# A gated attention and expert kernel: row tile and parameters in one transfer, context in one, new order of the normalisations, the exponential's table loaded behind the scaled context

## The chip, the cores and the metric

The kernel is one program that runs on all 8 cores of one Trainium2 chip, each core on its own share of the data, without any exchange between them. A core has a matrix engine (PE, also TensorE), a vector engine (DVE, VectorE), a scalar engine for table functions and scaled copies (ACT, ScalarE), a general engine (POOL, GpSimd) and a queue engine (SP, SyncE) that here only issues transfers. Sixteen DMA engines per core move the data. The metric is the device time in microseconds of the slowest core, as a median over runs.

## The reference

`x` has 4 x 256 rows of 128 numbers, the context 4 x 512 rows of 128. What is computed, cut to what matters:

```
x  = x + tanh(g_xattn) * xattn(layernorm(x), ctx)
x  = x + tanh(g_ffn)   * moe(layernorm(x))

xattn(x, context):
  xn = layer_norm(x, ln_g, ln_b);  cn = layer_norm(context, cln_g, cln_b)
  q  = (xn @ Wq) in 16 heads of 64, times 64 ** -0.5
  k, v = halves of cn @ Wkv            # one head of keys and values for all
  out  = softmax(q k^T) v  -> @ Wo
  out += (silu(gate) * h) @ Wff2       # h, gate = halves of xn @ Wff1

moe(x): 8 experts in 4 groups, 2 groups and then 4 experts chosen by
  sigmoid scores plus a bias, weights normalised and times 2.5; a shared expert
```

## The kernel before

**Tiling.** Core c takes 128 rows of `x` (one tile, its rows on the 128 partitions) and the 512 context rows of their batch, as four tiles (`JT` = 4, and `CT` = 2 is half of them). All weights go to every core. The heads are worked in pairs, 8 units; the exponentials of a unit come in two chunks.

**Order.** Nothing schedules the work: each engine has its own list, written out by hand, and semaphores tie the lists together. SP issues the loads in the order context (two halves, `ld_c[0]` and `ld_c[1]`), `wq`, `wf1`, `wof2`, `wgus`, `wd`, `wds` (lines 186 to 195). ScalarE issues the row tile `xs` (`ld_x`) and the parameters `pars` (`ld_p`): layer norm vectors, gates, the routing bias and the key and value weights (lines 475 and 476).

**The opening.** PE runs 14 matmuls on zeros (`WARMUPS`). VectorE computes statistics and moments of the tiles (`statistics`, `moments`), ScalarE the square roots (`std`, lines 516 to 520), VectorE the reciprocals (`inverses`). `NORMS` says in which order: first half of the context, row tile, second half. ScalarE scales the first half of the context into `zc` with the helper `nmr` (minus mean over deviation; line 524), VectorE the row tile into `zx` and the second half into `zc` (`normalised`). PE transposes `zx` (line 385), then the first and the second half of the context (`transpose_ctx`, line 261). ScalarE then scales and shifts the transposes into `xnT` (line 528) and the first half of `cnT` (line 531), VectorE the second half of `cnT` (line 647).

**What follows.** PE projects the queries in three batches (`QBATCH`: pairs 0 to 1, 2 to 4, 5 to 7; `project_queries`), the first behind `wq` and `xnT`, then the keys and the values. ScalarE copies the queries' high halves in 16 bits (`query_highs`, line 483), then the keys (`ka`, line 535), then takes the tanh of the gates (`tg`, line 536), then the values (`vm`, line 538). VectorE makes the low halves (`query_lows`, line 656), the low half of the keys (`kb`) and the maxima of the scores (`mx`, line 664). A function of ScalarE needs its table: the program has one load ahead of the square roots (line 513) and one ahead of the tanh (line 536), whose table serves the exponentials too. Behind this come the attention units, the output projection, and the routed experts.

Of the kernel before, what the change touches and what calls it, by code (L numbers as in the profile page):

```python
# [5 lines left out]
P = 128  # L6
# [3 lines left out]
ALU = mybir.AluOpType  # L10
# [6 lines left out]

def flamingo_gated_moe(nc, x, ctx_in, par, wq_d, wf1_d, wof2_d, wgus_d, wd_d, wds_d, out, dims):

    J, H, DH, FF, E, I = dims["J"], dims["H"], dims["DH"], dims["FF"], dims["E"], dims["I"]  # L20
    DIM = x.shape[1]
    NG, TKG, TOPK, ROUTE_SCALE = 4, 2, 4, 2.5
    EPG = E // NG
    assert x.shape[0] == P and DIM == P and 2 * DH == P and 2 * I == P and J % (2 * P) == 0
    EPS = 1e-5
    SM_SCALE = DH ** -0.5
    JT = J // P
# [15 lines left out]
    C_V = C_K + 2 * DH  # L43
    NORMS = [slice(0, CT), slice(JT, JT + 1), slice(CT, JT)]
    C_SHARED = 2 * E * I
# [4 lines left out]
    with ExitStack() as stack:  # L50
        def sb(name, shape, dt=F32):
            return stack.enter_context(nc.sbuf_tensor(name, shape, dt))

        def sem(name):
            return stack.enter_context(nc.semaphore(name))
# [18 lines left out]

        xs = sb("xs", [P, DIM])
        cs = sb("cs", [P, JT, DIM])
        pars = sb("pars", [P, par.shape[1]])
        wq = sb("wq", [P, H * DH])
# [60 lines left out]

        ld_c = [sem("ld_c0"), sem("ld_c1")]  # L140
        ld_x, ld_p, ld_q, ld_f = sem("ld_x"), sem("ld_p"), sem("ld_q"), sem("ld_f")
        ld_o, ld_g, ld_d = sem("ld_o"), sem("ld_g"), sem("ld_d")
# [40 lines left out]
        @block.sync  # L183
        def _(sp):

            c_t = ctx_in.rearrange("(p t) d -> p t d", t=JT)
            for half in range(2):
                ts = slice(half * CT, (half + 1) * CT)
                sp.dma_start(cs[:, ts, :], c_t[:, ts, :]).then_inc(ld_c[half], 16)  # L189
            sp.dma_start(wq[:, :], wq_d).then_inc(ld_q, 16)  # L190
            sp.dma_start(wf1[:, :], wf1_d).then_inc(ld_f, 16)
            sp.dma_start(wof2[:, :, :], wof2_d.rearrange("p (k d) -> p k d", d=DIM)).then_inc(ld_o, 16)
            sp.dma_start(wgus[:, :], wgus_d).then_inc(ld_g, 16)
            sp.dma_start(wd[:, :, :], wd_d.rearrange("p (k d) -> p k d", d=DIM)).then_inc(ld_d, 16)
# [43 lines left out]
        def _(pe):  # L238
# [150 lines left out]

            pe.wait_ge(ld_p, 16)  # L390
            pe.wait_ge(cnT_act, 1)
# [82 lines left out]
        def _(act):  # L474
            act.dma_start(xs[:, :], x).then_inc(ld_x, 16)
            act.dma_start(pars[:, :], par).then_inc(ld_p, 16)

# [36 lines left out]
            for i, ts in enumerate(NORMS):  # L514
                act.wait_ge(var_ready, i + 1)
                if i == 1:

                    nc.scalar.activation(std[:, ts], mv[:, ts, 1], ACT.Sqrt, bias=eps[:, 1:2], scale=1.0 + EPS).then_inc(std_ready, 1)
                else:
                    nc.scalar.activation(std[:, ts], mv[:, ts, 1], ACT.Sqrt, bias=eps[:, 0:1]).then_inc(std_ready, 1)  # L520

            act.wait_ge(nmr_ready, 1)
            for t in range(CT):
                last = nc.scalar.activation(zc[:, t, :], cs[:, t, :], ACT.Identity, bias=nmr[:, t:t + 1], scale=rstd[:, t:t + 1])
            last.then_inc(zc_ready, 1)
            act.wait_ge(ld_p, 16)
            act.wait_ge(xT_done, 1)
# [3 lines left out]
            nc.scalar.activation(cnT[:, 0:CT * P], b_ctx[0][:, 0:CT * P], ACT.Identity,  # L531
                                 bias=pars[:, C_CLN_B:C_CLN_B + 1], scale=pars[:, C_CLN_G:C_CLN_G + 1]).then_inc(cnT_act, 1)
            query_highs(0)
            act.wait_ge(k_done, 1)
# [49 lines left out]
        def _(dve):  # L584
# [39 lines left out]

            dve.wait_ge(ld_c[0], 16)
            stats_c0 = statistics(0)
            dve.wait_ge(ld_x, 16)
            stats_x = statistics(1)
            dve.wait_ge(chain, stats_c0)
            moments(0)  # L630
            dve.wait_ge(chain, stats_x)
            moments(1)
            dve.wait_ge(ld_c[1], 16)
            stats_c1 = statistics(2)
            inverses(0)
            dve.wait_ge(chain, stats_c1)
            moments(2)

            dve.wait_ge(rstd_ready, 1)
            nc.vector.scalar_tensor_tensor(nmr[:, :], mv[:, 0:CT, 0], -1.0, rstd[:, 0:CT], ALU.mult, ALU.mult).then_inc(nmr_ready, 1)  # L640
            inverses(1)
            normalised(1).then_inc(zx_ready, 1)
            inverses(2)
            normalised(2).then_inc(zc2_ready, 1)
            dve.wait_ge(ld_p, 16)
            dve.wait_ge(cT_done, 2)
# [182 lines left out]
```

## Time and profile before

| | before |
|---|---|
| median of 3 runs (lowest to highest) | 56.98 us (56.79 to 57.41) |
| profiled execution: span of the slowest core (core 6) | 54.8 us |
| spans of the 8 cores | 53.6 to 54.8 us |
| PE / VectorE / ScalarE / GpSimd busy, share of the span | 81% / 72% / 68% / 34% |
| chain that ended last: VectorE / PE / DMA | 44% / 23% / 14% |
| DMA packets, bytes | 1685, 3.49 MB |

The profiled execution's own time is its span, 54.8 us, and what lies around the span makes up the rest to the times of the runs. Busy shares are means over the whole span. The chain follows the work that ended last back from the end: at each step to what released it.

### The profile page before, as it was taken

To read this page: it belongs to the slowest core of one execution; us is meant where nothing else is said; L and a number is where in the kernel's file an instruction comes from. 1 tells how busy PE (TensorE), PEld (TensorE's weight loads), DVE (VectorE), ACT (ScalarE), POOL (GpSimd) and SP (SyncE) were. 2 spreads that over 40 slices of the span, in tenths; PEclk is the share of its full clock that TensorE was granted. 3 is DMA by queue.
4 is the path that set the end of the run, shared out by engine and by line. 5 is a ranking of instruction groups with operands and counts; after the bars stand their busy time and mean duration, and the time that the engine had idled before them with its cause. 6 is when DMAs were issued, how large, how long until landed. Compare 5 with 4: busy or idle time off the path is not lost.

```text
span 54.8 us, 1054 instructions; the slowest of 8 cores (53.6 to 54.8 us)
## 1 busy us (share of the span) xinstructions
PE 44.6 (81%) x357; PEld 29.4 (54%) x357; DVE 39.2 (72%) x102; ACT 37.5 (68%) x83; POOL 18.4 (34%) x29
## 2 busy tenths in 40 slices
PE   3999263989999999579797979999699969966920
PEld 1323043977676775175554638787698354414800
DVE  3014853299999989999999999989942716898220
ACT  0723293799999999969898998986392089944200
POOL 4700000000008596986676778806200000050000
PEclk9999999999999999999999999999999999999999
DMA  0499899999333000000000000000000000000001
GB/s 0 141 92 131 260 320 244 297 346 330 142 72 72 0 0 12 0 0 0 0 0 12 0 12 0 0 0 0 0 0 0 0 0 12 0 0 0 0 0 48
DMA packets 1685, 3.49 MB, mean 64 GB/s; under 512 B 208, under 2 KB 1040, under 8 KB 1680
## 3 DMA queue, kind: packets, MB, share of 16 engines
q1 hardware_dynamic: 1392, 3.25, 22.1%
q10 hardware_dynamic: 288, 0.17, 1.4%
q8 instruction: 3, 0.05, 0.4%
q14 instruction: 2, 0.02, 0.1%
HBM read 3.16 MB, written 0.07 MB: 59 GB/s over the span
## 4 chain that ended last, share of the span: by engine, by line
DVE 44%; PE 23%; DMA 14%; issue 9%; ACT 3%; SPq 1%; DVEq 0%
DVE mx L664 15%; PE ps L240 14%; DMA wq<-in_wq 14%; DVE on L674 9%; DVE qa L656 4%; DVE osum L673 3%; DVE osum L671 3%; PE ps L354 2%; PE ps L337 2%; SPq L189 1%; PE ps L455 1%; ACT qa L483 1%; PE ps L340 1%; DVE kb L686 1%; DVE rden L672 1%
## 5 line engine op out<-in xcount | busy, mean ns | idle before, releaser
L230 POOL TENSOR_TENSOR pl<-p,ph 128x512 f16<-128x512 f32 x14 | 16.1, 1156 | 20.1 <-ACT ph L502 20.1
L664 DVE TENSOR_REDUCE mx<-ps 128x2 f16<-128x1024 f32 x8 | 9.7, 1215 | 0.3 <-PE ps L240 0.2
L500 ACT ACTIVATE p<-ps 128x512 f32<-128x512 f32 x16 | 9.6, 598 | 0.2
L240 PE MATMUL ps<-warm 128*16 128x512 f16 x28 | 8.3, 455 | 0.9 <-POOL warm L209 0.9
L502 ACT ACTIVATE ph<-ps 128x512 f16<-128x512 f32 x15 | 9.0, 601 | 0.0
L674 DVE TENSOR_TENSOR on<-osum,rden 128x128 f32<-128x128 f32 x8 | 7.7, 961 | 0.3
L305 PE MATMUL ps<-qb,kb 65*128 65x256 f16 x32 | 6.1, 272 | 0.2 <-ACT qb L488 0.2
L340 PE MATMUL ps<-vm,ph 128*128 128x129 f16 x60 | 6.3, 221 | 0.0
L294 PE MATMUL ps<-qa,ka 128*128 128x256 f16 x32 | 6.1, 273 | 0.0
L342 PE MATMUL ps<-vm,pl 128*128 128x65 f16 x60 | 6.1, 193 | 0.0
L240 PEld LDWEIGHTS ps<-warm 128*16 128x16 f16 x28 | 2.7, 103 | 5.5 <-issue 2.8
L340 PEld LDWEIGHTS ps<-vm,ph 128*128 128x128 f16 x60 | 5.4, 98 | 0.0
L342 PEld LDWEIGHTS ps<-vm,pl 128*128 128x128 f16 x60 | 5.3, 98 | 0.0
L240 PE MATMUL ps<-ka,qa 128*128 128x512 f16 x16 | 4.8, 383 | 0.1
L354 PE MATMUL ps<-ident,on 128*128 128x128 f32 x8 | 2.6, 325 | 2.5 <-DVE on L674 2.5
L493 ACT ACTIVATE oT<-ps 128x128 f32<-128x128 f32 x8 | 2.2, 275 | 3.4 <-PE ps L354 3.4
L656 DVE TENSOR_TENSOR qa<-ps,qa 64x384 f16<-64x384 f32 (+1 forms) x6 | 3.1, 512 | 1.8 <-ACT qa L483 1.7
L235 POOL TENSOR_TENSOR h<-sg,us 128x256 f32<-128x256 f32 x1 | 0.7, 723 | 9.4 <-ACT sg L572 9.4
L294 PEld LDWEIGHTS ps<-qa,ka 128*128 128x128 f16 x32 | 2.7, 98 | 1.7
L483 ACT ACTIVATE qa<-ps 64x384 f16<-64x384 f32 (+1 forms) x6 | 2.7, 447 | 1.3 <-PE ps L240 1.2
L305 PEld LDWEIGHTS ps<-qb,kb 65*128 65x128 f16 x32 | 2.9, 98 | 1.1 <-issue 0.5
L354 PEld LDWEIGHTS ps<-ident,on 128*128 128x128 f32 x8 | 1.1, 138 | 4.2 <-DVE on L674 4.1
(118 smaller groups left out, 76.3 us busy)
## 6 DMA issues: line engine op xcount, KB each, us to landing
wof<-in_wof SPq DMA_DIRECT2D x1, 768.0 KB, 10.0
wgus<-in_wgus SPq DMA_DIRECT2D x1, 580.0 KB, 11.4
wq<-in_wq SPq DMA_DIRECT2D x1, 512.0 KB, 7.4
wf<-in_wf SPq DMA_DIRECT2D x1, 512.0 KB, 8.2
cs<-in_ctx SPq DMA_DIRECT2D x2, 128.0 KB, 3.8
wd<-in_wd SPq DMA_DIRECT2D x1, 256.0 KB, 10.8
qb<-qa SPq DMA_DIRECT2D x2, 96.0 KB, 2.0
pars<-in_par ACTq DMA_DIRECT2D x1, 103.0 KB, 4.7
```

Source lines behind the costliest of these rows:

```text
L230: nc.gpsimd.tensor_tensor(pl[:, n % PSLOTS, :], p32[:, n % PSLOTS, :], ph[:, n % PSLOTS, :], ALU.subtract).then_inc(pl_ready, 1)
L240: return nc.tensor.matmul(o, l, r, start=start, stop=stop)
L294: nc.tensor.matmul(o[:, i * 2 * P:(i + 1) * 2 * P], ka[:, k0:k0 + P], qa[:, hs, :], start=(i == 0), stop=False, skip_group_check=True)
L305: last = nc.tensor.matmul(o[:, i * 2 * P:(i + 1) * 2 * P], kb[:, k0:k0 + P], qb[:, hs, :], start=False, stop=True, skip_group_check=True)
L340: nc.tensor.matmul(o[:, h * VW:(h + 1) * VW], ph[:, n % PSLOTS, c0:c0 + P], vm[:, t, :], start=first, stop=False, skip_group_check=True)
L342: last = nc.tensor.matmul(o[:, ones], pl[:, n % PSLOTS, c0:c0 + P], vm[:, t, 0:OW], start=False, stop=end, skip_group_check=True)
L354: nc.tensor.transpose((bC if u == UNITS - 1 else bX)[:, 0:P], on[:, u % 2, :, :].rearrange("p h d -> p (h d)"), ident[:, :]).then_inc(t_do ...
L500: last = nc.scalar.activation(p32[:, n % PSLOTS, :], bank_of(n), ACT.Exp, scale=SM_SCALE)
L502: last = nc.scalar.activation(ph[:, n % PSLOTS, :], bank_of(n), ACT.Exp, scale=SM_SCALE)
L656: last = nc.vector.tensor_tensor(qa[DH:P, hs, :], o[h * DH:(h + 1) * DH, :, :], qa[0:DH, hs, :], ALU.subtract)
L664: nc.vector.tensor_reduce(mx[:, hs], bM, AX_X, ALU.max).then_inc(mx_ready, 1)
L674: nc.vector.tensor_tensor(on[:, u % 2, :, :], osum[:, u % 2, :, :], rden[:, u % 2, :].unsqueeze(2).broadcast_to([P, 2, DH]), ALU.mult).the ...
```

## The change

The host concatenates the row tile and the parameters into one input, `xpar`, of 128 rows of 334 numbers, and ScalarE issues one transfer for it (`ld_xp`); `xs` and `pars` are views of its tile `xp`. SP issues the whole context as one transfer (`ld_c`). `NORMS` puts the row tile first. On VectorE, the statistics of the row tile come first, then those of the context's first half, then the moments of both and the statistics of the second half; the row tile is normalised before `nmr` is computed, and the second half's moments follow behind `nmr`. The exponential's table is loaded by a one-element exponential behind the first half of `cnT`, and the load ahead of the tanh falls away.

```diff
-    NORMS = [slice(0, CT), slice(JT, JT + 1), slice(CT, JT)]
+    NORMS = [slice(JT, JT + 1), slice(0, CT), slice(CT, JT)]
...
-        xs = sb("xs", [P, DIM])
+        xp = sb("xp", [P, xpar.shape[1]])
+        xs, pars = xp[:, 0:DIM], xp[:, DIM:]
...
-            for half in range(2):
-                ts = slice(half * CT, (half + 1) * CT)
-                sp.dma_start(cs[:, ts, :], c_t[:, ts, :]).then_inc(ld_c[half], 16)
+            sp.dma_start(cs[:, :, :], c_t).then_inc(ld_c, 16)
...
-            act.dma_start(xs[:, :], x).then_inc(ld_x, 16)
-            act.dma_start(pars[:, :], par).then_inc(ld_p, 16)
+            act.dma_start(xp[:, :], xpar).then_inc(ld_xp, 16)
...
-                if i == 1:
+                if i == 0:
...
+            nc.scalar.activation(idle[:, 2:3], eps[:, 0:1], ACT.Exp)
             query_highs(0)
...
-            dve.wait_ge(ld_c[0], 16)
-            stats_c0 = statistics(0)
-            dve.wait_ge(ld_x, 16)
-            stats_x = statistics(1)
+            dve.wait_ge(ld_xp, 16)
+            stats_x = statistics(0)
+            dve.wait_ge(ld_c, 16)
+            stats_c0 = statistics(1)
+            dve.wait_ge(chain, stats_x)
+            moments(0)
             dve.wait_ge(chain, stats_c0)
-            moments(0)
-            dve.wait_ge(chain, stats_x)
             moments(1)
-            dve.wait_ge(ld_c[1], 16)
             stats_c1 = statistics(2)
             inverses(0)
+            normalised(0).then_inc(zx_ready, 1)
+            inverses(1)
+            dve.wait_ge(rstd_ready, 2)
+            nc.vector.scalar_tensor_tensor(nmr[:, :], mv[:, 0:CT, 0], -1.0, rstd[:, 0:CT], ALU.mult, ALU.mult).then_inc(nmr_ready, 1)
             dve.wait_ge(chain, stats_c1)
             moments(2)
-
-            dve.wait_ge(rstd_ready, 1)
-            nc.vector.scalar_tensor_tensor(nmr[:, :], mv[:, 0:CT, 0], -1.0, rstd[:, 0:CT], ALU.mult, ALU.mult).then_inc(nmr_ready, 1)
-            inverses(1)
-            normalised(1).then_inc(zx_ready, 1)
             inverses(2)
             normalised(2).then_inc(zc2_ready, 1)
```

VectorE's list at the opening, before; a row is a line, an operation, what it writes and reads, and what it waits for (`chain` is VectorE's own semaphore):

```order
L606 BN_STATS stats<-cs 128x6 [waits ld_c0]
L606 BN_STATS stats<-cs 128x6
L606 BN_STATS stats<-xs 128x6 [waits ld_x]
L611 BN_AGGR mv<-stats 128x2 [waits chain]
L611 BN_AGGR mv<-stats 128x2
L611 BN_AGGR mv<-stats 128x2 [waits chain]
L606 BN_STATS stats<-cs 128x6 [waits ld_c1]
L606 BN_STATS stats<-cs 128x6
L616 RECIPROCAL rstd<-std 128x2 [waits std_ready]
L611 BN_AGGR mv<-stats 128x2 [waits chain]
L611 BN_AGGR mv<-stats 128x2
L640 SCALAR_TENSOR_TENSOR nmr<-mv,rstd 128x2 [waits rstd_ready]
```

The same place in the changed kernel:

```order
L604 BN_STATS stats<-xp 128x6 [waits ld_xp]
L604 BN_STATS stats<-cs 128x6 [waits ld_c]
L604 BN_STATS stats<-cs 128x6
L609 BN_AGGR mv<-stats 128x2 [waits chain] x2
L609 BN_AGGR mv<-stats 128x2
L604 BN_STATS stats<-cs 128x6 x2
L614 RECIPROCAL rstd<-std 128x1 [waits std_ready]
L620 TENSOR_SCALAR zx<-xp,mv,rstd 128x128 [waits rstd_ready]
L614 RECIPROCAL rstd<-std 128x2 [waits std_ready]
L636 SCALAR_TENSOR_TENSOR nmr<-mv,rstd 128x2 [waits rstd_ready]
L609 BN_AGGR mv<-stats 128x2 [waits chain]
L609 BN_AGGR mv<-stats 128x2
```

The row tile's statistics have moved to the front, its normalisation ahead of `nmr`, and the second half's moments behind `nmr`.

ScalarE's list from the scaled `cnT` to the values, before:

```order
L531 ACTIVATE cnT<-ps,pars 128x256 [waits cT_done]
L483 ACTIVATE qa<-ps 64x2x128 [waits q_done]
L483 ACTIVATE qa<-ps 64x2x128
L535 ACTIVATE ka<-ps 128x512 [waits k_done]
L536 ACT_TABLE_LOAD
L536 ACTIVATE tg<-pars 128x2
L538 ACTIVATE vm<-ps 128x4x64 [waits v_done]
```

The same place in the changed kernel:

```order
L528 ACTIVATE cnT<-ps,xp 128x256 [waits cT_done]
L530 ACT_TABLE_LOAD
L530 ACTIVATE idle<-eps 128x1
L480 ACTIVATE qa<-ps 64x2x128 [waits q_done]
L480 ACTIVATE qa<-ps 64x2x128
L533 ACTIVATE ka<-ps 128x512 [waits k_done]
L534 ACTIVATE tg<-xp 128x2
L536 ACTIVATE vm<-ps 128x4x64 [waits v_done]
```

The table load has moved from behind the keys to in front of the first query copies, with a one-element activation behind it.

## Rows read from the trace of the kernel before

**Rows 1.** Spans of the cores: us from first to last instruction, mean granted clock.

```profile
core 0: 53.6 us, clock 1.000
...
core 6: 54.8 us, clock 1.000
```

**Rows 2.** Chain that ended last, core 6: start us, us, what (first 15 us).

```profile
1.18 0.42 SPq L189
...
1.65 7.42 DMA wq<-in_wq
...
12.56 1.13 DVE mx L664
...
14.05 0.55 DVE qa L656
```

**Rows 3.** Timeline of PE: start us, us, engine, line, operation; cores 6 and 0.

```profile
7.61 0.66 PE L261 MATMUL ps<-ident,zc 128*128 128x128 f32 x4 [0.21 <-ACT zc L524]
9.12 0.71 PE L240 MATMUL ps<-xnT,wq 128*128 128x128 f32 x4 [0.85 <-DMA wq<-in_wq]
...
12.11 1.50 PE L240 MATMUL ps<-xnT,wq 128*128 128x128 f32 x12
...
8.02 0.71 PE L240 MATMUL ps<-xnT,wq 128*128 128x128 f32 x4 [0.59 <-DMA wq<-in_wq]
```

**Rows 4.** Timeline of ScalarE, core 6, from the third square root.

```profile
6.49 0.29 ACT L520 ACTIVATE std<-mv,eps 128x2 f32<-128x2 f32 x1 [1.26 <-DVE mv L611]
6.69 0.86 ACT L524 ACTIVATE zc<-cs,nmr,rstd 128x128 f32<-128x128 f32 x2
...
8.09 0.56 ACT L531 ACTIVATE cnT<-ps,pars 128x256 f32<-128x256 f32 x1
9.87 0.77 ACT L483 ACTIVATE qa<-ps 64x256 f16<-64x256 f32 x2 [1.22 <-PE ps L240]
10.73 0.60 ACT L535 ACTIVATE ka<-ps 128x512 f16<-128x512 f32 x1
11.35 1.28 ACT L536 ACT_TABLE_LOAD   x1
12.64 0.20 ACT L536 ACTIVATE tg<-pars 128x2 f32<-128x2 f32 x1
12.76 0.37 ACT L538 ACTIVATE vm<-ps 128x256 f16<-128x256 f32 x1
13.02 0.97 ACT L483 ACTIVATE qa<-ps 64x384 f16<-64x384 f32 x2
```

**Rows 5.** Timeline of VectorE, core 6, the statistics of the context.

```profile
3.89 0.49 DVE L606 BATCH_NORM_STATS2 stats<-cs 128x6 f32<-128x128 f32 x2 [2.39 <-DMA cs<-in_ctx]
...
5.69 0.49 DVE L606 BATCH_NORM_STATS2 stats<-cs 128x6 f32<-128x128 f32 x2 [0.90 <-DMA cs<-in_ctx]
```

**Rows 6.** DMA issues, core 6: KB each, median us from issue to landing; ScalarE's queue.

```profile
1.16 0.46 ACTq L476 DMA_DIRECT2D pars<-in_par  x1
...
pars<-in_par ACTq DMA_DIRECT2D x1, 103.0 KB, 4.7
```

**Rows 7.** Timeline of VectorE, core 0, from the first landing.

```profile
3.60 0.49 DVE L606 BATCH_NORM_STATS2 stats<-cs 128x6 f32<-128x128 f32 x2 [2.10 <-DMA cs<-in_ctx]
4.00 0.28 DVE L606 BATCH_NORM_STATS2 stats<-xs 128x6 f32<-128x128 f32 x1
4.19 0.30 DVE L611 BATCH_NORM_AGGREGATE mv<-stats 128x2 f32<-128x6 f32 x3
4.41 0.45 DVE L606 BATCH_NORM_STATS2 stats<-cs 128x6 f32<-128x128 f32 x2
4.79 0.17 DVE L616 RECIPROCAL rstd<-std 128x2 f32<-128x2 f32 x1
...
5.10 0.16 DVE L616 RECIPROCAL rstd<-std 128x1 f32<-128x1 f32 x1
5.30 0.35 DVE L622 TENSOR_SCALAR zx<-xs,mv,rstd 128x128 f32<-128x128 f32 x1
```

More of the change, by code:

```diff
@@ L15, with flamingo_gated_moe @@
 C_LN_G, C_LN_B, C_CLN_G, C_CLN_B, C_GATES, C_BIAS = 0, 1, 2, 3, 4, 6
-def flamingo_gated_moe(nc, x, ctx_in, par, wq_d, wf1_d, wof2_d, wgus_d, wd_d, wds_d, out, dims):
+def flamingo_gated_moe(nc, xpar, ctx_in, wq_d, wf1_d, wof2_d, wgus_d, wd_d, wds_d, out, dims):
     J, H, DH, FF, E, I = dims["J"], dims["H"], dims["DH"], dims["FF"], dims["E"], dims["I"]
-    DIM = x.shape[1]
+    DIM = ctx_in.shape[1]
     NG, TKG, TOPK, ROUTE_SCALE = 4, 2, 4, 2.5
     EPG = E // NG
-    assert x.shape[0] == P and DIM == P and 2 * DH == P and 2 * I == P and J % (2 * P) == 0
+    assert xpar.shape[0] == P and DIM == P and 2 * DH == P and 2 * I == P and J % (2 * P) == 0
     EPS = 1e-5
@@ L72, in flamingo_gated_moe @@
         b_so, b_d = bank[5], bank[3]
-        xs = sb("xs", [P, DIM])
+        xp = sb("xp", [P, xpar.shape[1]])
+        xs, pars = xp[:, 0:DIM], xp[:, DIM:]
         cs = sb("cs", [P, JT, DIM])
-        pars = sb("pars", [P, par.shape[1]])
         wq = sb("wq", [P, H * DH])
@@ L138, in flamingo_gated_moe @@
         outt = sb("outt", [P, DIM])
-        ld_c = [sem("ld_c0"), sem("ld_c1")]
-        ld_x, ld_p, ld_q, ld_f = sem("ld_x"), sem("ld_p"), sem("ld_q"), sem("ld_f")
+        ld_c = sem("ld_c")
+        ld_xp, ld_q, ld_f = sem("ld_xp"), sem("ld_q"), sem("ld_f")
         ld_o, ld_g, ld_d = sem("ld_o"), sem("ld_g"), sem("ld_d")
@@ L388, in _ @@
             project_queries(0)
-            pe.wait_ge(ld_p, 16)
+            pe.wait_ge(ld_xp, 16)
             pe.wait_ge(cnT_act, 1)
@@ L525, in _ @@
             last.then_inc(zc_ready, 1)
-            act.wait_ge(ld_p, 16)
+            act.wait_ge(ld_xp, 16)
             act.wait_ge(xT_done, 1)
@@ L623, in normalised @@
                 return last
-            dve.wait_ge(ld_c[0], 16)
-            stats_c0 = statistics(0)
-            dve.wait_ge(ld_x, 16)
-            stats_x = statistics(1)
+            dve.wait_ge(ld_xp, 16)
[4 more added lines that the diff above has]
+            moments(0)
             dve.wait_ge(chain, stats_c0)
-            moments(0)
-            dve.wait_ge(chain, stats_x)
             moments(1)
-            dve.wait_ge(ld_c[1], 16)
             stats_c1 = statistics(2)
             inverses(0)
+            normalised(0).then_inc(zx_ready, 1)
+            inverses(1)
+            dve.wait_ge(rstd_ready, 2)
+            nc.vector.scalar_tensor_tensor(nmr[:, :], mv[:, 0:CT, 0], -1.0, rstd[:, 0:CT], ALU.mult, ALU.mult).then_inc(nmr_ready, 1)
             dve.wait_ge(chain, stats_c1)
             moments(2)
-            dve.wait_ge(rstd_ready, 1)
-            nc.vector.scalar_tensor_tensor(nmr[:, :], mv[:, 0:CT, 0], -1.0, rstd[:, 0:CT], ALU.mult, ALU.mult).then_inc(nmr_ready, 1)
-            inverses(1)
-            normalised(1).then_inc(zx_ready, 1)
             inverses(2)
             normalised(2).then_inc(zc2_ready, 1)
-            dve.wait_ge(ld_p, 16)
+            dve.wait_ge(ld_xp, 16)
             dve.wait_ge(cT_done, 2)
@@ L802 @@
     columns = [np.asarray(a).reshape(P, 1) for a in (L0_xattn_ln_g, L0_xattn_ln_b, L0_xattn_cln_g, L0_xattn_cln_b)]
+    par = np.concatenate(columns + [spread(a) for a in (g_xattn, g_ffn, L0_ffn_correction_bias)]
+                         + [Wkv[:, :DH], Wkv[:, :DH], Wkv[:, DH:]], axis=1)
     shared = {
-        "par": np.concatenate(columns + [spread(a) for a in (g_xattn, g_ffn, L0_ffn_correction_bias)]
-                              + [Wkv[:, :DH], Wkv[:, :DH], Wkv[:, DH:]], axis=1),
         "wq": Wq,
@@ L819 @@
         b, t = divmod(c, per_batch)
-        maps.append({"x": np.ascontiguousarray(x[b, t * P:(t + 1) * P]), "ctx": np.ascontiguousarray(ctx[b]), **shared})
+        maps.append({"xpar": np.ascontiguousarray(np.concatenate([x[b, t * P:(t + 1) * P], par], axis=1)), "ctx": np.ascontiguousarray(ctx[b]), **shared})
     nc = bacc.Bacc("TRN2", target_bir_lowering=False, num_devices=1)
-    names = ["x", "ctx", "par", "wq", "wf1", "wof2", "wgus", "wd", "wds"]
+    names = ["xpar", "ctx", "wq", "wf1", "wof2", "wgus", "wd", "wds"]
     args = [nc.dram_tensor(f"in_{n}", maps[0][n].shape, F32, kind="ExternalInput").ap() for n in names]
```

## The prediction, made before the changed kernel was run

> **What bounds the kernel now.** I read the view of all cores first, for the time that counts: that of the slowest core. Core 6 spans 54.8 us, core 0 only 53.6 [rows 1]. The chain of waits of core 6 comes next. Its first long piece is the query weights' transfer: 7.42 us, from 1.65 to 9.07. After it the path runs over PE, ScalarE and VectorE without a gap worth naming, through the scores' maxima at 12.56 and the second batch of low halves at 14.05 [rows 2]. The timeline of PE says the same: the context's four transposes start at 7.61 and take 0.66, so PE is free at 8.27, and then it sits 0.85 us idle until wq lands and the first query projection starts at 9.12 [rows 3].
>
> The two cores together show how a delay there is carried to the end. Core 0's projection starts at 8.02 and its span is 53.6; core 6's starts at 9.12 and its span is 54.8 [rows 1, 3]. The rest is 53.6 - 8.02 = 45.58 and 54.8 - 9.12 = 45.68 us: what is late at the first batch of query halves is late at the end, nearly one for one. So I take one instant, Q: the start of ScalarE's first copy of queries, 9.87 on core 6 [rows 4], and reckon the change by how far it moves Q. The span of 54.8 stands against a median of 56.98, so 2.18 us lie around the span; I keep them.
>
> **The transfers.** SP issued two halves of the context, the second at 1.18 and taking 0.42 [rows 2]; with one transfer wq is issued about 0.43 us earlier (1.65 less 0.47 with the gap at most). All later loads of SP (wf1, wof2, wgus, wd, wds) move up by as much. wq need not land earlier for it: the DMA engines may be what delays it. Its bounds are therefore 0 and 0.43 earlier, a landing at 8.65 to 9.08. By that branch alone Q is the landing plus 0.79 (9.08 to 9.87), so 9.44 to 9.87.
>
> What VectorE now waits for is different. Before, it began on half a context, at 3.89 on core 6, and the rest came at 5.69 [rows 5]. The parameters took 4.7 us to land on core 6, from 1.16 (they were issued after the row tile's 0.4 us), which is 5.9 [rows 6]; nobody needed them before the scaled transposes. After, VectorE's first instruction waits for the row tile and the parameters together, and the next for the whole context. Call T the moment when the context's first statistics start. Lower bound of T on the slowest core: the whole comes as soon as the first half did, about 3.9. Upper bound: the parameters' own latency, issued at 0.74 instead of 1.16, so 5.9 - 0.43 = 5.5, plus 0.2 for the row tile's statistics, 5.7. The merged transfers carry all the bytes of the second ones but are issued with the first ones, so neither row is clearly the nearer; I take the middle and round up a little, **T = 4.9**, because the second halves on this core were late by much more (5.69 - 3.89 = 1.80) than their later issue (0.44) explains.
>
> **The order on VectorE, and who stands behind it.** The row tile is not normalised before the context has landed: its moments are queued behind the context's statistics. From T I count with core 0's rows, where nothing had to be waited for [rows 7]. There the first statistics start at 3.60 and the first reciprocal at 4.79: 1.19, less 0.19 for the row tile's statistics (4.00 to 4.19), which now lie ahead of T: T+1.00. Reciprocal to the normalised row tile is 0.20 (5.10 to 5.30), and the next reciprocal can follow some 0.26 later (estimate: the 0.35 of that piece less the 0.1 by which neighbours overlap in these rows, as 4.41 + 0.45 over 4.79): T+1.46. Then nmr waits for that reciprocal, 0.20, and only behind it come the last two moments at T+1.70. ScalarE's three square roots run in order, and the third one needs these moments: with some 0.28 for the moments (estimate from the 0.30 of three) it starts at T+1.98. Thereafter the distances are those of core 6 [rows 4]: square root to the scaling of the context 0.20, that scaling 0.86, so T+3.04; PE starts its transposes 0.06 later (7.55 to 7.61, [rows 3, 4]), T+3.10; the scaled cnT starts 0.48 after that (8.09) and takes 0.56: T+4.14. Before, it ended at 8.65, which is 2.96 after 5.69. So the new order costs 1.18 us between the last landing and cnT, and on core 6 it would have cost nothing to anybody as long as wq came at 9.08.
>
> **The table load.** Before, it stood behind ka: ka ends at 11.33, the load takes 1.28, the tanh starts at 12.64, and the next piece, batch 1 of the queries, at 13.02 [rows 4]. That place was covered: PE's projections of batches 1 and 2 start at 12.11 and last 1.50 for twelve recorded matmuls [rows 3], six of which belong to batch 1, so it couldn't have started before about 12.9; and VectorE, which is on the path there, runs densely from 12.56 to 14.05 [rows 2]. Taking the load away there gives at most 0.1 us on ScalarE and nothing on the path. I cost it at 0 (bounds 0 and -0.1). Now it stands in front of the first query copies, behind cnT: T+4.14 + 1.31 (11.33 to 12.64) + 0.12 for the tiny exponential before the next activation may follow = **T+5.57**. Its cover there is the wait for wq. PE's projections could be done by T+3.76 + 0.75 (9.12 to 9.87) = T+4.5 if wq is there, so up to 1.0 us of the load is naked.
>
> The rows show no pause around a load: 0.02 us after ka's end it starts, and 0.01 us after its own end the tanh runs [rows 4]. The Trainium skill (ScalarE: Activation LUTs, What ACT_TABLE_LOAD costs) puts 1.28 us for the load and another 1.38 us for a drain on every switch. The trace agrees with the first number and not with the second. By the page, Q would be 1.38 us later and the sum 59.0.
>
> **Sum.** Q after = max(9.44 to 9.87 by wq, T + 5.57 by ScalarE) = 4.9 + 5.57 = 10.47. Before 9.87: +0.60 us. The span becomes 55.4 and the time 56.98 + 0.60 = **57.6 us**. The point from which ScalarE decides instead of wq is T = 9.87 - 5.57 = 4.30, or 3.87 if wq is the full 0.43 earlier. All else behind Q (maxima, scores, outputs, routing) is unchanged; the instruction lists there are the same.
>
> **The rivals.**
> *1. The transfers land together and early, and wq decides: faster.* The place is the DMA engines in the first 5 us. For it: core 0 had the second half of the context at 4.41 at the latest [rows 7], and the same bytes come in 256 rows instead of 512 (128 each for x, parameters and both halves), all of them queued at 0.74. Against it: the slowest core counts, and some core was late in this execution by 1.3 us. It decides from T below 3.87 on all cores; then Q is 9.44 and the time 56.98 - 0.43 = 56.55. To be faster by over 1% wq must land 0.57 earlier and T be under 3.73.
> *2. The load is hidden anyway: no change.* T between 3.9 and 4.8 gives Q from 9.5 to 10.4, within 0.5 us of before: 56.6 to 57.5.
> *3. The row tile with its parameters lands last, as late as the parameters did before.* T = 5.7 gives Q = 11.27, +1.40 and 58.4. It speaks for it that ScalarE's queue brought the parameters last on core 6 [rows 6]; against it, that they are now issued 0.43 earlier and without a transfer ahead.
> *4. The load holds ScalarE for longer than its own row.* If at its new place, with a deeper pipeline behind it, the engine stood once more for as long as the load takes (1.28), Q would be 11.75 and the time 57.6 + 1.28 = 58.9. Against it: 0.01 us between load and tanh [rows 4]. The Trainium skill's page ScalarE: Activation LUTs is what speaks for it, by its drain.
>
> **How the numbers follow.** My forecast (T from 4.8 to 5.6, time 57.5 to 58.3) 0.42; rival 1 0.17; rival 2 0.28; rival 3 0.10; rival 4 0.03. Within it I give 57.6, at its lower end, since T = 4.9 is about the middle of its bounds. A measurement of this kernel can tell about 1%, 0.57 us. Faster by over 1% is the part of rival 1 in which wq gains more than its earlier issue, 0.13; slower by over 1% is T above 4.87, nearly all of my forecast's range (0.38) with rivals 3 and 4: 0.51; the rest, 0.36, is within 1%. The range runs from a little below rival 1's price to rival 3's, 56.4 to 58.4; about 0.1 lies beyond it on each side.
>
> **What would show each step.** On the slowest core: the first statistics of the context near 4.9 (3.9 would be rival 1, 5.7 rival 3); third square root 2.0 us after it; cnT's end 4.1 after it; then the table load with no wait ahead, and the first query copies right behind it at T+5.6, with PE's four query matmuls ended 0.5 to 1 us earlier; no idle time named wq in front of ScalarE. Span less Q stays 44.9. If instead ScalarE's row of the first query copies says that it waited for PE, the load is hidden and my sum falls. If the statistics start before 4.3 on every core, my T was wrong; if Q is late but the end is not, the later part has slack that I deny.

## The result, and the profile after

The changed kernel takes 59.41 us (median of 4 runs, 58.95 to 60.37) against 57.19 us for the kernel before on the same chip (4 runs, 56.79 to 57.99). The ratio is 1.037, with a 95% interval of 1.028 to 1.046: clearly slower, by 2.1 us. I had forecast 57.6 us and a range up to 58.4. In many executions of these kernels one or a few cores show a halved TensorE clock; ratios with an interval leave out disturbed executions, so that they can differ from the ratio of two medians.

| | before | after |
|---|---|---|
| profiled execution: its time, span of the slowest core | 56.98 (median), 54.8 us (core 6) | 59.08, 57.3 us (core 1) |
| PE / VectorE / ScalarE busy, share of the span | 81% / 72% / 68% | 82% / 68% / 66% |
| chain: VectorE / PE / DMA / ScalarE | 44% / 23% / 14% / 3% | 37% / 31% / 8% / 9% |
| DMA packets | 1685 | 1397 |

The spans of the changed kernel's cores (as [rows 1]; three of eight):

```profile
core 1: 57.3 us, clock 0.970
...
core 4: 54.5 us, clock 1.000
...
core 7: 56.4 us, clock 0.968
```

The spread is 2.8 us where it was 1.2. The timeline of core 1, VectorE, ScalarE and PE in turn (start us, us, engine, line, operation; as [rows 3 to 5]):

```profile
5.33 0.29 DVE L604 BATCH_NORM_STATS2 stats<-xp 128x6 f32<-128x128 f32 x1 [3.84 <-DMA xp<-in_xpar]
5.54 0.47 DVE L604 BATCH_NORM_STATS2 stats<-cs 128x6 f32<-128x128 f32 x2
...
7.57 0.30 ACT L517 ACTIVATE std<-mv,eps 128x2 f32<-128x2 f32 x1 [0.94 <-DVE mv L609]
...
9.17 0.57 ACT L528 ACTIVATE cnT<-ps,xp 128x256 f32<-128x256 f32 x1 [0.18 <-PE ps L259]
9.75 1.28 ACT L530 ACT_TABLE_LOAD   x1
11.05 0.20 ACT L530 ACTIVATE idle<-eps 128x1 f32<-128x1 f32 x1
11.15 0.75 ACT L480 ACTIVATE qa<-ps 64x256 f16<-64x256 f32 x2
...
7.26 0.30 PE L383 MATMUL ps<-ident,zx 128*128 128x128 f32 x1 [0.39 <-DVE zx L620]
8.69 0.66 PE L259 MATMUL ps<-ident,zc 128*128 128x128 f32 x4 [1.14 <-ACT zc L521]
9.18 0.63 PE L238 MATMUL ps<-xnT,wq 128*128 128x128 f32 x4
9.88 1.95 PE L238 MATMUL ps<-cnT,xp 128*128 128x256 f32 x4
```

The row tile with its parameters is what VectorE waits for. T, the start of the context's statistics, is 5.54. The third square root starts 2.03 us later, the scaled context ends at 9.74 (T+4.20), the load has nothing ahead of it, and the first query copies follow at 11.15, T+5.61. PE's query matmuls, no longer released by the weights, end at 9.81 (T+4.27): 1.34 us of ScalarE's delay stand naked, that is, no other wait covers them. Core 7 reaches this place later still, though its span is 56.4:

```profile
5.80 0.47 DVE L604 BATCH_NORM_STATS2 stats<-cs 128x6 f32<-128x128 f32 x2
...
11.65 0.75 ACT L480 ACTIVATE qa<-ps 64x256 f16<-64x256 f32 x2
```

The transfers of core 1 (KB each, us from issue to landing; as [rows 6]): the merged one of ScalarE's queue lands like the parameters of before, and the weights (issued at about 1.2) are there by about 8.1, a microsecond before [rows 3].

```profile
wq<-in_wq SPq DMA_DIRECT2D x1, 512.0 KB, 6.9
...
xp<-in_xpar ACTq DMA_DIRECT2D x1, 167.0 KB, 4.6
```

Two more things bear on the time. In the stretches of core 1 (us of the stretch, its length, busy us of PE, of its weight loads, of VectorE, ScalarE and GpSimd, then granted clock, DMA share and GB/s) the clock is halved to 1.2 GHz, after PE idled 1.14 us ahead of the context's transposes:

```profile
8.00:10.00 2.00, 1.24 (x9) 1.08 (x10) 1.20 (x4) 1.80 (x5) 0.00 (x0) 0.99 1.00 299
10.00:12.00 2.00, 2.00 (x7) 1.64 (x7) 0.07 (x2) 1.95 (x5) 0.00 (x0) 0.50 1.00 329
```

Cores 0, 2, 3 and 5 idle 1.13 us at the same place without this (core 2 has a granted clock of 1.00 from 8 to 12 us), so the gap alone does not decide. And SP waits at the very end for the output's transfer, in the waits of cores 1 and 4:

```profile
SPq L50 <- DMA out_x<-outt: 2.3, 1, 2.3
...
SPq L50 <- DMA out_x<-outt: 1.2, 1, 1.2
```

The account of the slowest core's span, 57.3 - 54.8 = 2.5 us: first query copies at 11.15 instead of 9.87, 1.28; from there to the last VectorE instruction 42.75 instead of 42.64 (starts at 53.90 and 52.51), 0.11; behind it 3.40 instead of 2.29, 1.11, which is the output's wait. This wait is not the changed kernel's alone: it is 2.2 us on core 1 of the kernel before too, which was not the slowest there.

### The profile page after: what moved, and what is told of

Read it like the earlier page. It is cut to its first block, busy times and chain, and to the rows that moved or that the text cites. A ratio compares the mean times of both kernels' runs of the same rounds, so it can differ in the third digit from the quotient of the medians.

```text
span 57.3 us, 1053 instructions; the slowest of 8 cores (54.5 to 57.3 us)
## 1 busy us (share of the span) xinstructions
PE 47.1 (82%) x357; PEld 30.9 (54%) x357; DVE 39.0 (68%) x102; ACT 37.7 (66%) x84; POOL 18.5 (32%) x29
## 2 busy tenths in 40 slices
DMA packets 1397, 3.49 MB, mean 61 GB/s; under 512 B 176, under 2 KB 624, under 8 KB 1392
## 4 chain that ended last, share of the span: by engine, by line
DVE 37%; PE 31%; ACT 9%; DMA 8%; issue 8%; DVEq 0%
PE ps L238 22%; DVE mx L660 13%; DVE on L670 9%; DMA xp<-in_xpar 8%; DVE osum L669 3%; DVE osum L667 3%; ACT L566 2%; DVE qa L652 2%; DVE stats L604 2%; ACT qa L480 2%; PE ps L352 2%; ACT zc L521 2%; PE ps L335 1%; PE ps L453 1%; ACT sg L570 1%
## 5 line engine op out<-in xcount | busy, mean ns | idle before, releaser
L238 PE MATMUL ps<-warm 128*16 128x512 f16 x28 | 9.3, 499 | 0.9 <-POOL warm L207 0.9
L485 ACT ACTIVATE qb<-ps 1x256 f16<-1x256 f32 x8 | 3.0, 372 | 0.4
```

The lines of the kernel that those rows point to most:

```text
L238: return nc.tensor.matmul(o, l, r, start=start, stop=stop)
```

## The experiments

Theory A: the load stands naked on ScalarE, the order adds to the path, and the merged transfers by themselves are a gain. Theory B: the merged transfers land late, and this is the loss. I use one distance below: from L, the start of the row tile's statistics (which follows the landing of the merged transfer), to Q, the first query copies. In the changed kernel's core 1 it is 11.15 - 5.33 = 5.82 us. In the old order the row tile's statistics stand behind the context's and so start some 0.2 us behind the landing (experiment 4, core 7: issued at 0.74 and landed 4.9 us later, L at 5.86). Two kernels of the same order can be compared by L to Q as it is; between the orders 0.2 us of the difference are not the path's.

**1. The change without the early load** (`e1_late_load`).

```diff
-            nc.scalar.activation(idle[:, 2:3], eps[:, 0:1], ACT.Exp)
```

> The changed kernel with its early one-element exponential taken out, so that the table is loaded behind the keys again; transfers and order stay changed. Theory A (the load stands naked on ScalarE in front of the first query copies): the first query copies start at T + 4.5 instead of T + 5.6, T being the start of the context's first statistics on the slowest core, now released by PE's query matmuls; 1.0 us less than the changed kernel, ratio to before about 1.02, and no loss at the load's old place. Theory B (the merged transfers land late and this is all): as the changed kernel, 1.03 to 1.04.

Median 58.93 us (58.65 to 60.4, 4 runs; before 57.91). Seven of its cores did what theory A says (core 4: L 5.10, Q 9.62, so 4.52 instead of 5.82) and span 53.3 to 54.2. The eighth, core 6, spans 56.9:

```profile
8.73 0.66 PE L259 MATMUL ps<-ident,zc 128*128 128x128 f32 x4 [1.13 <-ACT zc L521]
9.22 1.06 PE L238 MATMUL ps<-xnT,wq 128*128 128x128 f32 x4
10.07 1.91 PE L238 MATMUL ps<-cnT,xp 128*128 128x256 f32 x4
...
10.32 0.77 ACT L480 ACTIVATE qa<-ps 64x256 f16<-64x256 f32 x2 [0.55 <-PE ps L238]
...
13.68 1.23 DVE L659 TENSOR_REDUCE mx<-ps 128x2 f16<-128x1024 f32 x1 [0.34 <-PE ps L238]
```

PE idles 1.13 us, and then its matmuls take nearly double (the keys' 1.91 where the kernel before has 1.03 on core 6). Here PE is waited for: the first maxima start 3.36 us after Q, where core 4 has 2.61. And the output's wait is long:

```profile
SPq L50 <- DMA out_x<-outt: 2.5, 1, 2.5
```

Core 6 spans 2.7 us more than core 4 (54.2). By their rows 0.3 of this is the later landing, 1.0 the halved clock (0.4 in L to Q, 0.6 from Q to the last VectorE instruction), and 1.3 lies behind that instruction, the output's wait. Neither theory had these two. All four executions have a core with a mean clock of 0.97 or less. The ratio of the medians, 58.93 to 57.91, is 1.018, which is theory A's figure, but both medians contain such disturbances; what is shown for theory A is the distance of 4.52 instead of 5.82.

**2. The kernel before with the early load** (`e2_early_load`; the line above added).

> The kernel before with only the early exponential added. Theory A: its cover is the wait for the query weights, which is thinner than 1.4 us: the first query copies start 1.43 us after the scaled context's end, which is 8.65 on the old slowest core, so at 10.08 instead of 9.87, and up to 1.0 us later on cores where the weights were early; the slowest core 0.2 to 0.4 us later, ratio 1.00 to 1.01. Theory B: hidden, 1.00, with the first query copies waiting for PE as before.

58.01 us (56.55 to 58.61, 10 runs) against 57.91: no difference that can be told. On core 2 the weights' wait hid the load, on core 1 it stood naked:

```profile
7.20 1.28 ACT L533 ACT_TABLE_LOAD   x1
9.49 0.77 ACT L483 ACTIVATE qa<-ps 64x256 f16<-64x256 f32 x2 [0.80 <-PE ps L240]
...
8.94 1.28 ACT L533 ACT_TABLE_LOAD   x1
10.34 0.76 ACT L483 ACTIVATE qa<-ps 64x256 f16<-64x256 f32 x2
```

Both happen, as the cover is the lateness of the weights behind the context, which differs from core to core.

**3. The kernel before with the new order** (`e3_new_order`): `NORMS`, the VectorE block and the row tile's index in ScalarE's loop as in the change, with `ld_x`, `ld_c[0]`, `ld_c[1]` waited for apart.

> The kernel before, with its four separate transfers and the late load, but the new order of statistics, moments and normalisation. Theory A: cnT ends 4.1 us after the second half of the context has landed instead of 3.0, PE's projections can be done 4.5 after it; with the landing at 5.7 the first query copies start at 10.2 instead of 9.87, ratio 1.005 to 1.01. Theory B: no difference, the weights still decide, 1.00.

58.03 against 57.91 us, ratio 1.003 (0.981 to 1.026), an interval too wide for the 0.5 to 1% of theory A. On core 0 the second half's statistics started at 5.80, cnT ended at 9.35 (3.55 later, where theory A had 4.1) and PE was free just as the weights were there: the order is covered by the weights, as theory B said. On core 7 it is not. There the weights landed 6.7 us after their issue at 1.64, but PE was still ahead of the context's transposes, behind the new order's gap and with a halved clock:

```profile
wq<-in_wq SPq DMA_DIRECT2D x1, 512.0 KB, 6.7
...
8.29 1.12 PE L261 MATMUL ps<-ident,zc 128*128 128x128 f32 x4 [1.14 <-ACT zc L524]
9.20 1.06 PE L240 MATMUL ps<-xnT,wq 128*128 128x128 f32 x4
```

**4. The two merges alone** (`e4_merges_only`): the change with the order and the load of before.

```diff
-    NORMS = [slice(JT, JT + 1), slice(0, CT), slice(CT, JT)]
+    NORMS = [slice(0, CT), slice(JT, JT + 1), slice(CT, JT)]
...
-            nc.scalar.activation(idle[:, 2:3], eps[:, 0:1], ACT.Exp)
...
-            dve.wait_ge(ld_xp, 16)
-            stats_x = statistics(0)
             dve.wait_ge(ld_c, 16)
-            stats_c0 = statistics(1)
+            stats_c0 = statistics(0)
+            dve.wait_ge(ld_xp, 16)
+            stats_x = statistics(1)
```

(and the moments, `nmr` and the row tile's index in ScalarE's loop as before.)

> Only the two merged transfers, with the order of before (context first) and the late load. Theory A (what the change lost is order and load; the earlier issue of the query weights is a gain): the last landing is at 5.3 on the slowest core, cnT ends 3.4 after it, the queries are ready at about 9.1 instead of 9.87: 0.7 us faster than before, ratio 0.987. Theory B (the merged transfers themselves are what costs): 1.00 to 1.03, the first query copies at 10 or later.

56.28 us (56.17 to 56.41, 4 runs), ratio 0.973 (0.964 to 0.982). All four lie below the lowest of the 19 executions of the kernel before (56.56). Theory B falls: the merged transfers land as late as in the changed kernel, and the kernel is the fastest of all. Part of its lead is the clock: 15 of those 19 executions have a core with a mean clock of 0.97 or less and none of these four has; the other four of before average 57.2, 0.9 us above experiment 4, nearer to the 0.7 of theory A. The core that comes to Q last is 7 (core 4 has the longest span, 54.4, by an output's wait of 2.7 us):

```profile
5.86 0.28 DVE L603 BATCH_NORM_STATS2 stats<-xp 128x6 f32<-128x128 f32 x1
...
9.38 0.77 ACT L480 ACTIVATE qa<-ps 64x256 f16<-64x256 f32 x2 [0.17 <-PE ps L238]
...
8.16 0.66 PE L259 MATMUL ps<-ident,zc 128*128 128x128 f32 x4 [0.21 <-ACT zc L521]
```

L to Q is 3.52 us, and PE idles 0.21 instead of 1.14 us ahead of the context's transposes.

**5, 6. Each merge alone** (`e5_ctx_merge_only`: one `sp.dma_start` for the context, `ld_c` one semaphore; `e6_xpar_merge_only`: `xpar`, `xp` and `ld_xp` alone).

> The kernel before with one edit: the whole context in one transfer (row tile and parameters stay apart). If the gain of the two merges comes from the query weights being issued 0.47 us earlier on SP, this has most of it: the weights' first matmul at 8.4 to 8.7 on the slowest core instead of 9.1, first query copies at 9.2 to 9.4, ratio 0.98 to 0.99. If it comes from fewer rows on ScalarE's queue, 1.00.

> The kernel before with the other edit alone: row tile and parameters in one transfer, the context in two halves. If the weights' issue is what counts, nothing is gained: ratio 1.00 (0.995 to 1.005), the first query matmul still released by the weights at about 9. If the rows on ScalarE's queue are what delays the weights, 0.98 to 0.99.

The context's merge alone took 59.22 us (57.81 to 59.97, 4 runs; before 57.95), far from either expectation. The trace is of the quickest of the four, so it does not show all that the others lost; each of the four has a core with a mean clock of 0.97 or less, down to 0.93. What it shows is that the weights' earlier issue did not help, for now the parameters came last (core 4, issue to landing; then its timeline):

```profile
wq<-in_wq SPq DMA_DIRECT2D x1, 512.0 KB, 7.1
...
pars<-in_par ACTq DMA_DIRECT2D x1, 103.0 KB, 7.3
```

```profile
8.46 0.46 ACT L526 ACTIVATE xnT<-ps,pars 128x128 f32<-128x128 f32 x1 [1.77 <-DMA pars<-in_par]
```

On the eight cores of the kernel before the parameters took 3.0 to 4.7 us [rows 6], here 6.1 to 7.8; ScalarE and PE then waited. ScalarE's queue is the same in both, the row tile and then the parameters, issued at 1.17. What changed is that the weights, on SP's queue, are issued at 1.16 and not at 1.65, so just ahead of the parameters, and on every core the parameters land 0.2 to 0.6 us behind them. That the parameters stood behind the weights' bytes fits this; no run tried it apart.

The parameters' merge alone: 57.53 us (10 runs), ratio 0.999 (0.988 to 1.010), the weights still the releaser on most cores. Yet from Q to the last VectorE instruction that kernel takes only 41.9 to 42.1 us on every core, where before takes 42.5 to 42.7 and experiment 5 42.5 or more; five of its eight cores give this back at the end, by 3.4 to 3.9 us behind that instruction instead of 2.3. So the gain of experiment 4 has two parts: with both merges each queue's first transfer brings all that is wanted and the weights land sooner (at 7.1 to 8.4 us on its eight cores, 7.8 to 9.1 before), and something in the attention units is half a microsecond shorter.

**What became shorter there.** VectorE and GpSimd in the fourth unit, in experiment 4 on core 7 and then in the changed kernel on core 1:

```profile
30.96 0.29 DVE L669 TENSOR_TENSOR osum<-ps,osum 128x128 f32<-128x128 f32 x1
31.28 0.29 DVE L670 TENSOR_TENSOR on<-osum,rden 128x128 f32<-128x128 f32 x1
31.73 1.22 DVE L660 TENSOR_REDUCE mx<-ps 128x2 f16<-128x1024 f32 x1 [0.16 <-PE ps L238]
...
31.40 1.19 POOL L228 TENSOR_TENSOR pl<-p,ph 128x512 f16<-128x512 f32 x1 [0.55 <-ACT ph L499]
```

```profile
33.11 1.20 DVE L670 TENSOR_TENSOR on<-osum,rden 128x128 f32<-128x128 f32 x1
34.24 1.21 DVE L660 TENSOR_REDUCE mx<-ps 128x2 f16<-128x1024 f32 x1
...
33.01 1.15 POOL L228 TENSOR_TENSOR pl<-p,ph 128x512 f16<-128x512 f32 x1 [0.33 <-ACT ph L499]
```

The product `on` takes 0.29 us if it starts ahead of GpSimd's subtraction, and 1.20 if it starts 0.1 us behind it: it then ends 0.15 us after GpSimd does (33.01 + 1.15 = 34.16, and 34.31). The Trainium skill (SBUF — State Buffer, Terms) has VectorE and GpSimd arbitrate for one pair of ports, and the loser blocked for the other's full instruction; the rows agree. No run moved GpSimd's subtraction by itself. In `e6_xpar_merge_only`, `e4_merges_only` and all others with `xpar` and the late load, ScalarE's first `p` of the fourth unit starts 0.38 to 0.40 us after `oT` instead of 0.17, GpSimd's subtraction comes that much later, and `on` slips in ahead of it. The first six `on` of a core are long, long, long, short, short, long in these eight kernels, on 64 of 64 cores (short: under 0.4 us), and all long in the eight kernels with separate transfers or with the early load, again on 64 of 64. What holds ScalarE's `p` for 0.2 us there the traces don't name; it goes by the program alone.

**7. The whole change, PE filled** (`e7_all_filled`).

```diff
             nc.tensor.transpose(b_x[:, 0:P], zx[:, :], ident[:, :]).then_inc(xT_done, 1)
+            for _ in range(3):
+                mm(bO[0:WARM_ROWS, :], warm[:, :], warm[:, 0:1].broadcast_to([P, 512]))
...
             last.then_inc(v_done, 1)
+            for _ in range(2):
+                mm(bO[0:WARM_ROWS, :], warm[:, :], warm[:, 0:1].broadcast_to([P, 512]))
```

> The whole change, and PE kept busy where it waits: three matmuls on zeros behind the row tile's transpose, two behind the values. If the halved TensorE clock on the late cores costs the change something beyond its late query copies, it goes: no core with a granted clock of 0.5 between 8 and 14 us, slowest core 0.3 to 1.2 us earlier, 58.3 to 59.0 us, ratio 1.01 to 1.025. If the clock only costs where nobody waits, the same time as the change, 59.3.

No core has a mean clock of 0.97 or less in any of 4 executions (0.979 is the lowest), where each of the four of the changed kernel had one, and the time stays: 59.12 us, ratio 1.035 (1.020 to 1.050). On core 5 L is 5.47 and Q 11.29, 5.82 again, at full clock. In the whole change the clock costs nothing that these times can tell, since PE has 1.34 us to spare while ScalarE loads.

**8. The merges with the early load** (`e9_merges_early_load`).

> The two merged transfers with the order of before, plus the early load. If the load is naked on ScalarE there, the first query copies start 1.43 us after the scaled context's end whatever the core, which is 1.25 us later than with the merges alone: about 57.4 us against 56.3, ratio 0.995. If PE decides, as with the merges alone, 0.973.

Core 3's timeline:

```profile
5.71 0.28 DVE L604 BATCH_NORM_STATS2 stats<-xp 128x6 f32<-128x128 f32 x1
...
9.07 1.28 ACT L530 ACT_TABLE_LOAD   x1
10.48 0.76 ACT L480 ACTIVATE qa<-ps 64x256 f16<-64x256 f32 x2
```

L to Q is 4.77, so the load costs 1.25 us there. From Q to the last VectorE instruction it takes 42.49 instead of 42.12 (experiment 4), as its `on` are all long: 0.37 more, 1.62 in all. The time was 58.28 us (56.69 to 58.5, 4 runs), 2.0 above experiment 4; the long waits for the output (below) are on four of its eight cores, the four with the longest spans. One execution took only 56.69, so the 2.0 is not the load's price alone; shown for the load are the 1.25 and the 0.37.

**9. The merges alone, with the weights held back** (`e12_weights_after_inputs`).

```diff
+            sp.wait_ge(ld_c, 16)
+            sp.wait_ge(ld_xp, 16)
             sp.dma_start(wq[:, :], wq_d).then_inc(ld_q, 16)
```

> The two merges alone, and SP waits for both merged transfers to land before it issues the query weights and all later loads. If the weights' bytes are what makes the merged transfers late on the slow cores, the row tile's statistics start at 4.0 to 4.4 on every core instead of 4.6 to 5.9. If the lateness is the transfers' own or the memory's (all cores reading at once), the slow cores stay at 5.3 or later. The weights land some 3 us later than otherwise in both, so the whole is slower, 57.5 to 59 us.

One run, 60.69 us, above the expected range: three cores show a halved clock (means of 0.93 to 0.97) and all eight wait 2.2 to 3.0 us for the output. With nothing but the two merged transfers issued, L is still 5.92 on core 3 and 5.26 on core 4, between 4.5 and 5.0 on the rest; in experiment 4 it was above 5.2 on five cores. So a core can be as late without the weights' bytes. Whether the bytes make more cores late one execution can't say, and what makes them late was not found.

**10, 11. Variants of the best, and the kernel before filled** (`e8_merges_two_warmups`: `WARMUPS` 16; `e11_row_tile_last`: both halves' statistics and moments ahead of the wait for the row tile, and 16; `e10_before_filled`: 16, and two more matmuls on zeros behind `transpose_ctx(1)`).

> The two merges alone with 16 instead of 14 matmuls on zeros at the start, so that PE idles 0.9 us less ahead of the row tile's transpose. If a core's halved clock is what is left of disturbance there, none is left and the slowest core gains up to 0.5 us (56.0, ratio 0.97); if the two merges had no such core anyway, the same 56.3; if the two matmuls stand in the transposes' way, 56.7.

> As the last, and the reverse of the change's order: both halves of the context first, the row tile last, since it lands last. From the row tile's statistics to the first query copies 3.0 to 3.3 us instead of 3.5 (one pair of statistics and moments fewer behind it), so 0.2 to 0.5 us faster than the merges alone, ratio 0.965. Rival: ScalarE's and PE's order holds the row tile back behind nothing, no gain, 0.973.

> The kernel before with PE kept busy: 16 matmuls on zeros at the start and two more behind the context's transposes, where it waits for the query weights. If halved clocks on single cores (8 to 14 us) set the time of many of its executions, the median falls from about 57.9 to 56.8 and no core shows them; if not, 57.9 or slower by the 0.3 us that the fillers may stand in the way.

Sixteen matmuls: 56.44 us, ratio 0.991 (0.984 to 0.999), the time of the merges alone. Row tile last: 57.07 us, 1.004 (0.993 to 1.014), a miss. The row tile lands 0.2 us after the context (4.9 and 5.1 us after the issue, core 4), but its statistics now stand behind four statistics and four moments, 1.07 us:

```profile
5.66 0.87 DVE L603 BATCH_NORM_STATS2 stats<-cs 128x6 f32<-128x128 f32 x4 [4.17 <-DMA cs<-in_ctx]
...
6.73 0.26 DVE L603 BATCH_NORM_STATS2 stats<-xp 128x6 f32<-128x128 f32 x1
```

L to Q is 3.33, nearly as expected, but from the context's statistics to Q it is 4.41 instead of 3.92. On the slowest cores this did not decide: the last VectorE instruction starts at 52.12 on this core 4 and at 52.26 on core 7 with sixteen matmuls alone, and the spans are 55.8 and 54.6, for all eight cores wait 2.3 to 2.8 us for the output here.

The kernel before, filled: 57.26 us against 57.65, ratio 1.001 (0.990 to 1.013); a mean clock of 0.97 or less came in 1 of its 6 executions instead of 7 of 11, and the time hardly follows.

**12, 13. The new order without the load, filled, beside the merges alone** (`e13_order_filled`: experiment 1 with the three matmuls of experiment 7; `e14_merges_again`).

> The whole change without the early load (as in the first experiment), and three matmuls on zeros behind the row tile's transpose, where the new order leaves PE idle for 1.1 us. In the first experiment only one core was slow, and it was the one with the halved clock. If the new order costs by that clock alone, no core shows it now, the slowest core spans 54 to 55 us and the time is 56.2 to 56.6, ratio 0.975 to 0.985. If it costs by its longer path on the late cores, 57.0 to 58.6.

> The two merges alone once more, beside the last: 56.3 us, no core with a halved clock, 0.3 us or less from the filled new order if the order's path costs little (it is 0.8 us longer behind a late landing), 0.5 or more below it otherwise.

56.98 us (56.53 to 57.97, 5 runs), 0.988 (0.976 to 0.999), and 56.36 us (55.91 to 58.9, 6 runs), 0.977 (0.967 to 0.986), on one chip. Core 1 of the filled order, with its three matmuls in the gap:

```profile
7.82 0.82 PE L238 MATMUL ps<-warm 128*16 128x512 f16 x3
9.02 0.66 PE L259 MATMUL ps<-ident,zc 128*128 128x128 f32 x4 [0.38 <-ACT zc L523]
...
10.17 0.77 ACT L482 ACTIVATE qa<-ps 64x256 f16<-64x256 f32 x2
```

From 58.93 us (experiment 1, on another chip, where before took 57.91) to 56.98 (before: 58.11) by three matmuls on zeros, and a mean clock of 0.97 or less came in none of 5 executions instead of all 4. In the traces of the two latest cores, which both wait long for the output, the distance from L to the last VectorE instruction fell from 53.23 - 5.38 = 47.85 to 52.30 - 5.66 = 46.64, so 1.2 us are shown to be the clock's; the rest of the 1.95 is not resolved. The 0.6 between 56.98 and 56.36 is near the 0.8 by which the new order's path is longer (below), but the two intervals overlap.

The merges alone are not free of the halved clock, against what I had expected. It came in one of their ten executions, the 58.9 of experiment 13, on the core where the row tile landed last (L 6.69). In experiment 10 core 7 was as late (L 6.68) and PE idled longer, but its clock was 1.000. The row tile's transpose and the keys on both:

```profile
8.48 0.31 PE L383 MATMUL ps<-ident,zx 128*128 128x128 f32 x1 [1.71 <-DVE zx L619]
...
10.23 1.99 PE L238 MATMUL ps<-cnT,xp 128*128 128x256 f32 x4
...
8.47 0.30 PE L383 MATMUL ps<-ident,zx 128*128 128x128 f32 x1 [2.38 <-DVE zx L619]
...
10.16 1.10 PE L238 MATMUL ps<-cnT,xp 128*128 128x256 f32 x4
```

So how long PE idles does not decide by itself whether its clock is halved. What else does is open.

## Why the prediction was wrong

**The direction was right and the size was not.** For the slowest core I forecast a span of 55.4 us, and it was 57.3. Of the 1.9 between them 0.64 is the term T, 0.04 the path from T to Q, and 1.22 the part behind Q, which I had put at no change. (What lies around the span was 59.08 - 57.3 = 1.8 and not the 2.2 that I kept, 0.4 the other way.)

**T was mis-sized.** I gave 4.9 for the slowest core, from bounds of 3.9 and 5.7. It was 5.54 on core 1 and 5.80 on core 7; every kernel with both merges has a core whose L lies between 5.3 and 6.7. Rival 3, to which I gave 0.10, describes what happened to the landing. My upper bound had the right row, the parameters' latency (4.7, [rows 6]) counted from the earlier issue: the merged transfer took 4.6 and 4.8 us from 0.74. The mistake was to take the middle between the bounds. The time is that of the latest of eight cores, for which a middle is the wrong choice: the upper bound is the forecast.

**The part behind Q was held fixed without a reason for its end.** I kept it at 44.9 us of span. It was 46.15 on core 1: 0.11 more up to the last VectorE instruction, and 1.11 behind it, as SP waited 2.3 us instead of 1.2 for the output's transfer. One core of the kernel before had waited as long, so its trace could have warned me. That such a wait fell on the core which was late anyway was bad luck: core 7, latest at Q, has a short one and spans 56.4.

**The working from T to Q held.** I had cnT's end at T+4.14 and Q at T+5.57; measured T+4.20 and T+5.61, the same 5.60 or 5.61 on seven of eight cores (core 7, with a halved clock, 5.85). The third square root came at T+2.03 for my 1.98, the end of PE's query matmuls at T+4.27 for my 4.5, so that "1.0 us of the load is naked" was 1.34. With the measured T of 5.80 my sum would have given Q = 11.37 and 58.5 us, still 0.9 short of the median. The halved clock, which I did not name, lengthened Q by 0.24 on core 7 and cost nothing that the times can tell (experiment 7), but only because the load hid it.

**The table load.** Its price and its lost cover are shown: 5.82 against 4.52 us from L to Q with the new order (experiment 1), 4.77 against 3.52 with the old (experiments 8 and 4). At its old place it was free, as I said: taking it away there shortened nothing. I had bounded this at 0 to -0.1; with `xpar` it even lengthens what follows Q, by 0.37 (experiment 8). The rows again show no pause of 1.38 us behind a load (9.75 + 1.28, next at 11.05), so rival 4 and the drain of the Trainium skill (ScalarE: Activation LUTs, What ACT_TABLE_LOAD costs) did not appear; the 1.28 us did.

**The order.** I priced it at 1.18 us between the last landing and cnT. In L to Q it is 1.0 (4.52 against 3.52) to 1.05 (5.82 against 4.77), and as L stands some 0.2 behind the landing in the old order, 0.8 from the last landing to Q. The 1.18 was too high because I took the old order's 2.96 from a trace in which the first half had come 1.8 us earlier and was already worked off. Its second effect, PE's 1.1 us gap between the transposes, I had not read out of my own distances, though they contain it.

**The merges.** I put 0 to 0.43 us on the weights' earlier issue, a landing at 8.65 or later. They landed by about 8.1 on core 1, which did not matter, since ScalarE decided. Between the last cores at Q of before and of the merges alone Q is 9.38 instead of 9.87, 0.49; there it is the merged transfers' landing that decides and no longer the weights. The time gained more, because from Q to the last VectorE instruction it is 42.1 instead of 42.6 us (51.50 - 9.38, 52.51 - 9.87): the two `on` that slip in ahead of GpSimd. These 1.0 us are about the 0.9 against the executions of before without a halved clock; the rest of the 1.6 between the medians is not taken apart. "All else behind Q is unchanged" was right for the changed kernel up to the output, but only because the early load takes this gain away again.

**Why three edits cost more than they seem to.** Taking the load out of the change leaves 58.93, taking the order out 58.28; taking both gives 56.28 (medians, with the halved clocks and the output's waits in them; in L to Q it is 4.52, 4.77 and 3.52 from 5.82, and the two prices simply add). Each edit alone on the kernel before is within noise (58.01 and 58.03 against 57.91), since on most of its cores the weights come last there. The merges removed that cover and made both visible.

## What to carry to other kernels

Moving a table load (or any fixed piece) into a wait is free only while that wait is longest on every core; an edit that shortens the wait, made in the same step, takes the cover away, so price the two together. For a time set by the latest of eight cores, put the upper bound of a landing into the sum, not the middle. When an order leaves PE a gap of a microsecond ahead of matmuls, ask for the clock too: three matmuls on zeros took 1.2 us off the latest core. And before a slow core is laid to one cause, take its span apart: on the slow core of experiment 1 the wait at the end (1.3 us) was larger than the clock (1.0).

## What the runs showed that I had not expected

- The output's transfer (64 KB) lands either 1.2 us after SP begins to wait or 2.2 to 3.0. From the last VectorE instruction to the end it took over 3 us on 3 of 40 cores in the five profiled kernels with separate row tile and parameters, and on 38 of 88 in the eleven with `xpar`. What the merged input has to do with it, if anything, is open; it was not tried.
- An earlier issue in one queue can cost a transfer in the other: with the weights issued on SP 0.01 us ahead of the parameters instead of 0.5 behind them, the parameters' latency rose from at most 4.7 to at most 7.8 us, although their own queue was the same.
- A shift of 0.2 us on ScalarE decided whether VectorE's product of 0.29 us stood 1.20 us beside GpSimd, and was worth half a microsecond at the end.
- A halved clock (1.2 GHz) came mostly on single late cores after PE had idled for about a microsecond or more, but other cores idled as long at full clock. It cost 1.0 us up to the last VectorE instruction where PE was waited for (experiment 1), and 0.24 us at Q on core 7 of the changed kernel, where ScalarE was.
